# Writing out the loop over the middle batches of a transformer block on one core

### What does this kernel compute?

```python
x = layer_norm(hidden, ln1_g, ln1_b)
q, k, v = split(x @ c_attn_w + c_attn_b)
hidden = attention(q, k, v, causal) @ attn_proj_w + attn_proj_b + hidden
x = layer_norm(hidden, lnx_g, lnx_b)
q = x @ q_attn_w + q_attn_b
k, v = split(ctx @ x_kv_w + x_kv_b)
hidden = attention(q, k, v, scorer_logits, tril k=2) @ x_proj_w + x_proj_b + hidden
x = layer_norm(hidden, ln2_g, ln2_b)
return hidden + gelu(x @ fc_w + fc_b) @ mlp_proj_w + mlp_proj_b
```

### What does the change do?

The loop is gone. `iterations` writes out all passes from -1 to 9, each with its own number. The bookkeeping for a pass whose number is in a register goes with it (`dense_of`, `PER_LOOP`, the register arithmetic in `Seen`). `PLAN`, `UNUSUAL`, tiles, transfers and semaphores stay.

```diff
-FIRST, LOOP_FROM, LOOP_TO, END = -1, 3, NB - 2, NB + 2
+FIRST, END = -1, NB + 2
...
-        n = STARTED[self.like].get(name, 0) + self.within.get(name, 0)
-        if isinstance(self.i, int):
-            return n
-        assert n > 0, name
-        return n + (self.i - LOOP_FROM) * (STARTED[LOOP_FROM + 1][name] - STARTED[LOOP_FROM][name])
+        return STARTED[self.like].get(name, 0) + self.within.get(name, 0)
...
         def iterations(eng, body, after_first=None):
 
-            for like in range(FIRST, LOOP_FROM):
+            for like in range(FIRST, END):
                 body(like, like)
                 if like == FIRST and after_first:
                     after_first()
-            with eng.Fori(LOOP_FROM, LOOP_TO) as i:
-                body(LOOP_FROM, i)
-            for like in range(LOOP_TO, END):
-                body(like, like)
...
-                made = dense_of(like, i)
+                made = BEFORE[like]
```

More of the change, by code:

```diff
@@ L203, with __init__ @@
             _count[_key] = _count.get(_key, 0) + 1
-PER_LOOP = BEFORE[LOOP_FROM + 1] - BEFORE[LOOP_FROM]
-assert PER_LOOP % 2 == 0
 class Seen:
-    def __init__(self, like, i):
-        self.like, self.i, self.within = like, i, {}
+    def __init__(self, like):
+        self.like, self.within = like, {}
     def after(self, name, part):
@@ L218, in __call__ @@
     def __call__(self, name):
-        n = STARTED[self.like].get(name, 0) + self.within.get(name, 0)
-        if isinstance(self.i, int):
-            return n
-        assert n > 0, name
-        return n + (self.i - LOOP_FROM) * (STARTED[LOOP_FROM + 1][name] - STARTED[LOOP_FROM][name])
+        return STARTED[self.like].get(name, 0) + self.within.get(name, 0)
 def ordered(like, i):
-    seen = Seen(like, i)
+    seen = Seen(like)
     for item in items(like, i):
@@ L364, in block_kernel @@
         block = stack.enter_context(nc.Block())
[L366 to L370, removed]
         def wait(eng, sem_, value):
@@ L772, in body @@
             def body(like, i):
-                made, k = dense_of(like, i), 0
+                made, k = BEFORE[like], 0
                 for (name, part, blike, b, at, g), seen in ordered(like, i):
```

### Where does the old version spend its time?

One profiled execution on the slowest core, in us unless ns is written; L12 is line 12 of the kernel. 1 busy time (PEld: TensorE's weight loads), 2 busy tenths in 40 slices (PEclk: granted clock), 3 DMA queues, 4 the chain that ended last, 5 costly groups with the idle time before them and its releaser, 6 DMA issues.

```text
span 1322.5 us, 22082 instructions
## 1 busy us (share of the span) xinstructions
PE 1116.2 (84%) x7360; PEld 670.9 (51%) x7360; DVE 786.8 (59%) x1898; ACT 614.5 (46%) x1154; POOL 434.6 (33%) x805
## 2 busy tenths in 40 slices
PE   4394775888989999889989799899989999948967
PEld 2142442545455655556455555566456645534635
DVE  3471663576776677656767577667756677417513
ACT  1052242454664457444655357445744475505433
POOL 3041151243424342423524242434323243403220
PEclk9587796889999999999999899999989999988989
DMA  9406344908063543626081533626090800080000
GB/s 222 56 19 77 52 52 61 114 17 98 16 85 49 75 52 44 90 40 88 2 111 27 78 46 44 90 39 88 13 116 10 105 17 1 10 103 2 17 0 17
DMA packets 50391, 74.11 MB, mean 56 GB/s; under 512 B 6472, under 2 KB 24808, under 8 KB 50281
## 3 DMA queue, kind: packets, MB, share of 16 engines
q1 hardware_dynamic: 50281, 72.68, 40.0%
HBM read 17.45 MB, written 4.19 MB: 16 GB/s over the span
## 4 chain that ended last, share of the span: by engine, by line
PE 59%; issue 14%; DVE 10%; DMA 9%; ACT 6%; POOL 2%; SPq 1%; DVEq 0%; ACTq 0%; POOLq 0%
PE dense L515 14%; PE dense L521 12%; PE pv_out L588 10%; PE scores L574 8%; PE max_scores L556 7%; DVE row_max L789 5%; PE dense L509 3%; PE max_scores L559 3%; DMA q_stack_cross<-max_rows 3%; DMA q_stack_self<-parts_q 3%; DMA q_stack_self<-max_rows 2%; ACT probs L679 2%; DVE rest_k L822 1%; PE dense L611 1%; ACT inner L704 1%
## 5 line engine op out<-in xcount | busy, mean ns | idle before, releaser
L679 ACT ACTIVATE probs<-scores 128x512 f32<-128x512 f32 (+3 forms) x768 | 383.4, 529 | 455.7 <-PE scores L574 451.3
L789 DVE TENSOR_REDUCE row_max<-max_scores 128x1 f32<-128x512 f32 (+6 forms) x1024 | 445.6, 482 | 238.5 <-PE max_scores L559 233.9
L946 POOL TENSOR_SCALAR_AFFINE_SELECT probs<-probs 128x256 f32<-128x256 f32 x512 | 210.0, 430 | 464.1 <-ACT probs L679 463.3
L556 PE MATMUL max_scores<-k_stack_self,q_stack_self 96*128 96x512 bf16 (+3 forms) x512 | 148.7, 319 | 72.2 <-issue 56.0
L556 PE MATMUL max_scores<-k_stack_cross,q_stack_cross 99*128 99x512 bf16 (+3 forms) x512 | 145.8, 312 | 38.0 <-issue 31.7
L574 PE MATMUL scores<-q_stack_cross,k_stack_cross 101*128 101x512 bf16 (+3 forms) x512 | 135.4, 308 | 31.2 <-DMA q_stack_cross<-max_rows 19.6
L574 PE MATMUL scores<-q_stack_self,k_stack_self 98*128 98x512 bf16 (+3 forms) x512 | 137.1, 310 | 17.5 <-ACT probs L679 10.0
L521 PE MATMUL dense<-mlp_w,inner 128*128 128x256 f32 x512 | 127.7, 396 | 8.5 <-DVE rest_k L822 5.0
L515 PE MATMUL dense<-feat_b,fc_w 128*128 128x512 f32 x256 | 124.1, 610 | 3.0 <-ACT rest_k L713 1.1
L521 PEld LDWEIGHTS dense<-mlp_w,inner 128*128 128x128 f32 x512 | 97.5, 196 | 28.4 <-DVE rest_k L822 6.5
L556 PEld LDWEIGHTS max_scores<-k_stack_self,q_stack_self 96*128 96x128 bf16 x512 | 51.7, 101 | 108.9 <-issue 68.1
(11 more groups left out here) (95 smaller groups left out, 1500.7 us busy)
## 6 DMA issues: line engine op xcount, KB each, us to landing
q_stack_self<-parts_q SPq DMA_DIRECT2D x48, 256.0 KB, 9.5
k_stack_self<-parts_k SPq DMA_DIRECT2D x48, 256.0 KB, 15.5
q_stack_cross<-parts_q SPq DMA_DIRECT2D x48, 256.0 KB, 9.0
k_stack_cross<-parts_k SPq DMA_DIRECT2D x48, 256.0 KB, 12.7
x_in<-in_x SPq DMA_DIRECT2D x8, 512.0 KB, 10.7
x_in<-in_ctx SPq DMA_DIRECT2D x8, 512.0 KB, 10.4
hidden<-in_x SPq DMA_DIRECT2D x8, 512.0 KB, 13.4
out_y<-hidden SPq DMA_DIRECT2D x32, 128.0 KB, 1.7
```

The costliest lines, as they stand in the source:

```text
L556: pe.matmul(max_scores[:, bank, c0:c0 + W[q]], q_stack[at.kind][0:rows_, head, q * P:(q + 1) * P], k_stack[at.kind][0:rows_, head, 0:W[q]] ...
L679: nc.scalar.activation(probs[:, head % (2 * GH), c0:c0 + w], scores[:, part % EXP_BANKS, 0:w], ACT.Exp, scale=SCALE).then_inc(exp_done, 1)
L789: last = nc.vector.tensor_reduce(row_max[:, g % 2, c:c + 1], max_scores[:, part % MAX_BANKS, c0:c0 + W[q]], AX.X, ALU.max)
L946: nc.gpsimd.affine_select(out=v, in_=v, compare_op=ALU.is_ge, fill=0.0, base=q0 - kb * P + LAST[at.kind], pattern=[[0, 2], [1, P]], channe ...
```

### How long did it take before?

| | |
|---|---|
| median of 3 runs | 1323.19 us (1321.65 to 1323.44) |
| profiled execution | 1324.19 us |
| its span, from the first to the last instruction | 1322.5 us |
| mean granted TensorE clock | 0.933 of 2.4 GHz |
| TensorE matmuls, busy | 1116.2 us (84%) |
| VectorE, busy | 786.8 us (59%) |
| ScalarE, busy | 614.5 us (46%) |
| GpSimd, busy | 434.6 us (33%) |

### What was expected?

TensorE, busy 84% of the span, was taken to set the pace. Two taken branches at 16.8 us plus 0.15 us of register work took 1324.19 to 1307.2 us, then 1306.2 as median; range 1301 to 1314.

### Did it help?

Faster: a run takes 1.4% less time than it did.

The changed kernel takes 1303.64 us in the median of four runs (1300.59 to 1307.52), the kernel before beside it 1322.52. The ratio is 0.9859 with a 95% interval of 0.9830 to 0.9888: 1.4% faster, where 1306.2 us and 1.3% were forecast. The profiled execution is the slowest of the four: 1307.52 us, with a span of 1305.8.

What follows compares the result with a forecast made beforehand.

Steps and rivals of the forecast that it cites:

- The sum: Whole kernel: 16.8 us for two taken branches plus 0.15 us of register work, 16.95 us saved.
- heads of passes 3 to 6: TensorE's stretches from the last attention-output turn to a pass's first fc matmul; 47 to 49 us expected in all passes.
- the last step: From profiled execution to median of runs: the median was taken to lie 1.00 us lower, 1307.2 to 1306.2 us.
- The price of a taken branch: At the loop's jump into passes 4 and 5: 8.55 and 8.25 us over a 47.35 us stretch without one.
- The cause: Behind the loop's branch, VectorE waits 8.81 us ahead of x_in's statistics for its instructions, not for data.
- The parts of that price: Pass 4: TensorE idle 1.57 and 4.17 us, about 2.1 us at half clock, under a microsecond waiting for VectorE.
- The data rival: Ahead of x_in's statistics, VectorE's 8.81 us are a data wait and stay; only 7.2 us gained, 1316.0 us; chance 0.05.
- Register arithmetic: Computing registers for the loop's waits: removal saves 0.15 us in pass 3, bounds −1.0 and 0.3.
- stalls of straight code: VectorE's written-out code comes late behind six transfers, about 8.4 us each; three such stalls give 1331.4 us; chance 0.04.
- More code in a straight line: Two more copies of the loop's body: fetched while present code runs, so priced at nothing.
- The rest of the passes: First fc matmul to next last attention-output turn, passes 3 to 6: 376.6 us, no shift expected, allowance −3.7 and +4.3.

Runs made afterwards that it cites:

- the kernel with two turns: Against the kernel before, the loop covers passes 3 and 4 only and pass 5 is written out, leaving one taken branch per engine: 1313.57 us, ratio 0.9933.
- the three others' loop: Against the kernel before, only ScalarE, GpSimd and SyncE keep the loop; TensorE and VectorE are written out: 1308.87 us, ratio 0.9879.
- VectorE's and 64 memsets: Against the kernel before, only VectorE keeps the loop, with 64 tiny memsets of an unused tile ahead of its first pass: 1314.06 us, ratio 0.9931.

### Why was the prediction right?

*The sum.* 16.95 us were forecast. The heads of passes 3 to 6 gave back 0.6, 8.7, 7.8 and −0.2, where 0.15, 8.55, 8.25 and 0 had been forecast; that they add up to 16.9 is in part luck. In step with them, the profiled execution went from 1324.19 to 1307.52 us, where the sum had said 1307.2. The median came out 2.6 us under the forecast, from the last step alone: I took the median to lie 1.00 us below the profiled execution, as before, and it lay 3.88 below. The four runs go with the clock: 1307.52 us at a mean granted clock of 0.939, 1304.86 at 0.942, 1302.42 at 0.944, 1300.59 at 0.946.

*The price of a taken branch from passes of the same trace.* Right: 8.55 and 8.25 were read off, and 55.9 − 47.2 = 8.7 and 55.6 − 47.8 = 7.8 came back. The kernel with one taken branch lost half.

*The cause.* Code, not data. The shift by 64 and 112 instructions moved VectorE's wait away from the statistics and back in behind them, and taking the six transfers away cut it from 9.10 to 1.45 us. The Trainium skill, Runtime: NRT & Kernel Launch, section Instruction fetch mechanics, says that a taken branch out of the present window makes the engine wait for the target's code; TensorE's 3615 ns taken against 79 not taken agree.

*The parts of that price.* Wrong as an account. I summed TensorE's idle times, its low clock and a remainder for VectorE to the 8.5 us. The runs with one engine's loop show that TensorE's pause and VectorE's lie side by side: alone they cost 6.5 and 10 us a head. In the whole loop VectorE's decides when TensorE resumes, and TensorE's own pause costs nothing more. The data rival's price, 1316.0, rested on the same addition; with VectorE's waits kept and TensorE's branch gone, the kernel took 1327.9.

*Register arithmetic.* 0.15 us forecast for the head of pass 3, 47.5 − 46.9 = 0.6 measured there. That is no price yet: the heads of the changed kernel alone lie between 46.9 and 47.8, and in the kernel with two turns pass 3 with registers took 47.3, as long as pass 5 without. No run tells it from the spread of the heads.

*A reading that misled.* Against stalls of straight code I held that heads 2 and 6 have a DMA share of 0.65 and 0.66, more than the 0.55 of heads 4 and 5. The shares are averages over stretches of different length: 0.66 of 47.2 us and 0.55 of 55.9 us are both about 31 us of busy DMA. The transfers are as many in either; what holds is that the head of pass 6 has them and no wait.

*More code in a straight line.* Priced at nothing, and no wait of that kind stands in the heads after. *The rest of the passes.* No shift forecast, 377.3 against 376.6 measured.

*Open.* Two kernels that keep the loop on some engines, with heads close to the written-out ones, took longer than 1303.64 and 1305.27: 1308.87 us with the three others' loop, though its interval overlaps that of the changed kernel, and 1314.06 with VectorE's and 64 memsets, clear of it. The second's profiled execution took 1311.57 us, 4.05 more than that of the changed kernel; in passes 3 to 6 its rests are 4.2 us longer and its heads 1.5. Its median lies 2.5 us higher still, and what those executions lost is not shown. Nor is why the load of `hidden` comes late in some passes.

### What carries over to other kernels?

A loop's branch is paid mostly behind it: on VectorE the instruction lasts 63 ns and the stops behind it 2.65 and 8.81 us, on TensorE 3.6 us stand in the branch and 4.17 behind it. Look at each engine's first two stops after the jump, and at what the DMA engines carry just then, since code comes by the same way as data. Where the same body also stands outside the loop, the trace of before holds the control, and differences at equal places give a price that sums of idle times don't, because pauses of engines that wait for each other overlap. If a loop has to stay, look at bulk transfers right behind the jump, and count where the code's pieces end. Moving such transfers can cost more than it saves: here the move lengthened the kernel with the loop by 49 us.

### What did the runs show of the hardware?

- VectorE's code comes in pieces of 128 instructions: with shifts of 0, 64 and 112 its long wait stood ahead of the 6th instruction from the branch's target, nowhere, and ahead of the 22nd. It comes over q14, whose packets are 8192 bytes: 40 of them in the changed kernel, 49 with VectorE's loop alone, 40 with TensorE's alone.
- For such a piece VectorE waited 9.10 us behind six transfers of 256 KB, and 1.45 us without them.
- A pause of one engine can be cheaper for being shared: with the pauses of TensorE and VectorE together a head lasted 55.9 us, with VectorE's alone 57.7. With both, TensorE's low clock fell into a time in which it had to wait anyway; with VectorE's alone it fell behind the wait.
